# Second MLP layers of a vision tower: from plain fp32 matmuls to three products of fp32r halves

## The diff under test

All three second layers become three products: high gelu by high weight, high by low, low by high. ScalarE writes the gelu into a ring of three chunks, waits for it and copies it into fp32r (the high part); GpSimd subtracts to get the low part, six times a group in each stage. The ring makes gelu k wait for the low part of chunk k-3. In patch, the second layer is summed by feature, with the weights stationary and 512 token columns moving (30 matmuls a group), so that the copies by token and the eight transposes go; the 64 rest features come out as two halves, which VectorE adds. In mlp and last, a token tile stays stationary: a 384-column matmul (high and low weights side by side) and a 192-column one for each k and tile, and VectorE adds the two halves of the sum. The weights are split once by VectorE, in patch and (fc2, the same helper) in last. Some patch buffers are shared, the mlp stage's normalisation moves to the head of the next turn, and the statistics' aggregates come after all four tiles. The last stage gets the same second layer, ScalarE copies and GpSimd subtractions; there the subtractions stand between the power and `base`.

```diff
+def split_pair(dve, raw, pair, steps, n=0):
+    dve.tensor_copy(pair[:, :, 0, :], raw).then_inc(steps, 1)
+    dve.wait_ge(steps, n + 1)
+    return dve.tensor_tensor(pair[:, :, 1, :], raw, pair[:, :, 0, :].bitcast(F32), ALU.subtract)
...
                     if active(1):
                         wait(pe, w["done"]["ff"], w["counts"]["ff"])
                         if isinstance(i, int) and i == GROUPS:
-                            wait(pe, y_ready, 2 * (i - 1))
+                            wait(pe, gelued, KM * (i - 1))
                             keep_warm(pe, idle, ps_h[0], 14)
...
                         for k in range(KM):
-                            if k < 2:
-                                wait(pe, y_ready, 2 * (i - 1))
-                            else:
-                                wait(pe, gelued, KM * (i - 1) + k - 1)
+                            wait(pe, gelued, KM * (i - 1) + k - 1)
                             packed_layer(pe, ps_h[k % 2][:, :], w["ff1_high"], w["ff1_low"], xT, span(k, P)).then_inc(hidden, 1)
-                        for t in range(TILES):
-                            wait(pe, y_copied, TILES * (i - 1) + t - 1)
-                            for k in range(KM):
-                                if t == 0:
-                                    wait(pe, gelued, KM * (i - 1) + k + 1)
-                                last = pe.matmul(ps_y[t % 2][:, 0:DIM], hT[:, k, span(t, P)], w["ff2"][:, k, :],
-                                                 start=(k == 0), stop=(k == KM - 1))
-                            last.then_inc(y_summed, 1)
...
+                        pe.wait_ge(ff2_split, 3)
+                        wait(pe, y_ready, 2 * (i - 1))
+                        pair = w["ff2_pair"]
+                        def low_products(k):
+                            wait(pe, h_low, KM * (i - 1) + k + 1)
                             for c in range(2):
-                                last = pe.transpose(ps_h[c][:, span(t, P)], y[:, t, feature_cols(c)], w["ident"][:, :])
-                        last.then_inc(y_turned, 1)
+                                cols = pair[:, k, 0, 0:P] if c == 0 else ff2_rest[:, k, :, :].rearrange("p a n -> p (a n)")
+                                last = pe.matmul(ps_y[c][:, :], cols, hT_low[:, k, :], start=False, stop=(k == KM - 1))
+                            return last
+                        for k in range(KM):
+                            pe.wait_ge(h_high, KM * (i - 1) + k + 1)
+                            for a in range(2):
+                                pe.matmul(ps_y[0][:, :], pair[:, k, a, 0:P], hT_high[:, k, :], start=(k == 0 and a == 0), stop=False)
+                            pe.matmul(ps_y[1][:, :], ff2_rest[:, k, :, :].rearrange("p a n -> p (a n)"), hT_high[:, k, :], start=(k == 0), stop=False)
+                            if k > 0:
+                                low_products(k - 1)
+                        low_products(KM - 1).then_inc(y_mm, 1)
...
                         for k in range(KM):
                             wait(act, hidden, KM * (i - 1) + k + 1)
-                            act.activation(hT[:, k, :], ps_h[k % 2][:, :], ACT.Gelu_apprx_tanh,
+                            wait(act, h_low, KM * (i - 1) + k + 1 - HRING)
+                            act.activation(hT[:, k % HRING, :], ps_h[k % 2][:, :], ACT.Gelu_apprx_tanh,
                                            bias=w["ff1_b"][:, k:k + 1]).then_inc(gelued, 1)
-                        for t in range(TILES):
-                            wait(act, y_summed, TILES * (i - 1) + t + 1)
-                            wait(act, y_turned, i - 1)
-                            act.activation(y[:, t, :], ps_y[t % 2][:, 0:DIM], ACT.Copy).then_inc(y_copied, 1)
-                        for c in range(2):
-                            wait(act, y_turned, i)
-                            wait(act, y_stored, 32 * (i - 1))
-                            rows, at = (slice(0, P), 0) if c == 0 else (slice(REST, P), 2)
-                            act.activation(yT[rows, at, :], ps_h[c][rows, :], ACT.Identity,
-                                           bias=w["ff2_col"][rows, c:c + 1]).then_inc(y_high, 1)
+                            if k == 0:
+                                wait(act, y_mm, i - 1)
+                            act.wait_ge(gelued, KM * (i - 1) + k + 1)
+                            act.activation(hT_high[:, k, :], hT[:, k % HRING, :], ACT.Copy).then_inc(h_high, 1)
+                        act.wait_ge(y_mm, i)
+                        wait(act, y_stored, 32 * (i - 1))
+                        act.activation(y_rest[REST:P, :], ps_y[1][0:REST, :], ACT.Identity,
+                                       bias=w["ff2_col"][0:REST, 1:2]).then_inc(rest_moved, 1)
+                        act.activation(yT[:, 0, :], ps_y[0][:, :], ACT.Identity, bias=w["ff2_col"][:, 0:1]).then_inc(y_high, 1)
+                        act.wait_ge(rest_summed, i)
+                        act.activation(yT[REST:P, 2, :], y_rest[REST:P, :], ACT.Copy).then_inc(y_high, 1)
                         wait(act, y_ready, 2 * i)
                         for a in range(2):
                             act.dma_start(y_dram[2 * (i - 1) + a], yT[:, :, span(a, PART)].bitcast(F32)).then_inc(y_stored, 16)
...
                     if active(0):
                         wait(pool, varied, i + 1)
                         pool.tensor_tensor(rstd[:, :], vare[:, :], power[:, :], ALU.pow).then_inc(rooted, 1)
+                    if active(1):
+                        for k in range(KM):
+                            pool.wait_ge(h_high, KM * (i - 1) + k + 1)
+                            pool.tensor_tensor(hT_low[:, k, :], hT[:, k % HRING, :], hT_high[:, k, :].bitcast(F32),
+                                               ALU.subtract).then_inc(h_low, 1)
+                    if active(0):
                         for t in range(TILES):
                             wait(pool, normed, TILES * i + t + 1)
-                            pool.tensor_tensor(xg[:, t, :], xn[:, t, :], w["ln_g"][:, :], ALU.mult).then_inc(gained, 1)
+                            pool.tensor_tensor(xr[:, t, :], xr[:, t, :], w["ln_g"][:, :], ALU.mult).then_inc(gained, 1)
...
-                    wait(dve, normed, TILES * i)
+                    wait(dve, placed, TILES * i)
...
+                        for n, chunks in enumerate((slice(0, TILES), slice(TILES, KM))):
+                            split_pair(dve, ff2_raw[n], w["ff2_pair"][:, chunks, :, :], ff2_step, n).then_inc(ff2_split, 1)
+                        dve.wait_ge(ff2_split, 2)
+                        dve.tensor_copy(ff2_rest[:, :, :, :], w["ff2_pair"][:, :, :, P:DIM].bitcast(F32)).then_inc(ff2_split, 1)
...
                     if active(1):
-                        for c in range(2):
-                            wait(dve, y_high, 2 * (i - 1) + c + 1)
-                            if c == 0:
-                                dve.scalar_tensor_tensor(yT[:, 1, :], ps_h[0][:, :], w["ff2_col"][:, 0:1], yT[:, 0, :].bitcast(F32),
-                                                         ALU.add, ALU.subtract).then_inc(y_ready, 1)
-                            else:
-                                dve.scalar_tensor_tensor(yT[0:REST, 2, :], ps_h[1][REST:P, :], w["ff2_col"][REST:P, 1:2],
-                                                         yT[REST:P, 2, :].bitcast(F32), ALU.add, ALU.subtract).then_inc(y_ready, 1)
+                        dve.wait_ge(rest_moved, i)
+                        dve.tensor_tensor(y_rest[REST:P, :], ps_y[1][REST:P, :], y_rest[REST:P, :], ALU.add).then_inc(rest_summed, 1)
+                        dve.wait_ge(y_high, 2 * (i - 1) + 1)
+                        dve.scalar_tensor_tensor(yT[:, 1, :], ps_y[0][:, :], w["ff2_col"][:, 0:1], yT[:, 0, :].bitcast(F32),
+                                                 ALU.add, ALU.subtract).then_inc(y_ready, 1)
+                        dve.wait_ge(y_high, 2 * i)
+                        dve.wait_ge(rest_summed, i)
+                        dve.tensor_tensor(yT[0:REST, 2, :], y_rest[REST:P, :], yT[REST:P, 2, :].bitcast(F32),
+                                          ALU.subtract).then_inc(y_ready, 1)
...
-                        wait(pe, gelued, KM * i)
                         for t in range(TILES):
                             wait(pe, added, TILES * (i - 1) + t - 1)
-                            layer(pe, ps_f[t % 2][:, 0:DIM], [hT[:, k, span(t, P)] for k in range(KM)],
-                                  [w["ff2"][:, k, :] for k in range(KM)]).then_inc(summed, 1)
+                            for k in range(KM):
+                                if t == 0:
+                                    pe.wait_ge(h_high, KM * (i - 1) + k + 1)
+                                pe.matmul(ps_f[t % 2][:, 0:2 * DIM], hT_high[:, k, span(t, P)],
+                                          w["ff2_pair"][:, k, :, :].rearrange("p a n -> p (a n)"), start=(k == 0), stop=False)
```

(49 more changed lines are left out.)

## The computation

```python
def ff(y):                                   # 192 -> 768 -> 192
    return gelu_tanh(y @ ff1_w + ff1_b) @ ff2_w + ff2_b

x = layernorm(patches @ patch_w + patch_b) + pe
x1 = x
x = sparse_attn(ff(x)) + x1                  # ff here: "patch" stage
x = ff(x) + x                                # same ff weights: "mlp" stage
...                                          # cosine attention, router, window attention
h = h + bits * (gelu(ln(h) @ fc1_w + fc1_b) @ fc2_w + fc2_b)   # "last" stage
out = h + lra_up(select * lra_down(h))
```

## The kernel as it stood

| | |
|---|---|
| profiled execution, its own time | 1229.33 us |
| its span | 1227.5 us |
| PE busy / DVE / ACT / POOL | 1128.2 / 702.7 / 587.7 / 407.0 us |
| 40 to 200 us (patch): busy PE / DVE / ACT / POOL | 159.72 / 52.72 / 52.74 / 38.52 of 160.00 us |
| 412 to 536 us (mlp): the same | 124.00 / 63.16 / 51.06 / 19.85 of 124.00 us |
| 1050 to 1200 us (last): the same | 150.00 / 72.11 / 49.27 / 19.09 of 150.00 us |
| granted TensorE clock in those three stretches | 1.00 |
| one gelu, 128x512 (L453, L1379, L1878) | 689 ns |
| ScalarE copy of 128x512 into fp32r (L261) | 0.60 us |
| GpSimd 128x192, two tensors (L487) | 641 ns |
| first layer of one group in mlp: from one end of the second layer to the transposes | 470.5 to 477.5 us |
| start of the second layer, two mlp groups running | 462.65 and 479.32 us |
| last stage, one group: first layer starts, GpSimd's power starts, second layer starts | 1098.49, 1101.81, 1106.57 us |

### Its profile

How to read it: one execution, slowest core, us unless ns; L and a number is a source line. 1 busy time by engine, 2 the same in 40 slices (tenths; PEclk the granted TensorE clock), 3 DMA queues, 4 the chain that set the end, 5 groups by cost and what they waited for, 6 DMA issues and landing times. The chain is left out here.

```text
span 1227.5 us, 27895 instructions
## 1 busy us (share of the span) xinstructions
PE 1128.2 (92%) x10028; PEld 933.6 (76%) x10028; DVE 702.7 (57%) x1682; ACT 587.7 (48%) x1121; POOL 407.0 (33%) x581
## 2 busy tenths in 40 slices
PE   6999999699997999977999997789699997999997
PEld 6999998678885899954555555565588886989987
DVE  3332342068885464444999986656288883454542
ACT  0333323168874444433666665545378873233231
POOL 2122111147775111122544542211177772011010
PEclk8999999689999999987999999778699998999999
DMA  9723312113331111111111112554223322132231
GB/s 255 221 91 114 129 64 77 39 42 90 106 91 54 39 46 45 38 39 26 37 29 38 34 24 60 162 160 133 77 75 99 106 61 72 41 93 65 52 80 40
DMA packets 107894, 96.55 MB, mean 79 GB/s; under 512 B 21014, under 2 KB 101465, under 8 KB 106778
## 3 DMA queue, kind: packets, MB, share of 16 engines
q1 hardware_dynamic: 101402, 89.02, 25.2%
q10 hardware_dynamic: 6400, 6.29, 1.5%
HBM read 54.26 MB, written 34.73 MB: 73 GB/s over the span
## 5 line engine op out<-in xcount | busy, mean ns | idle before, releaser
L1193 POOL TENSOR_TENSOR cos_probs<-cos_probs,cos_rtotal 128x384 f32<-128x384 f32 x64 | 53.2, 832 | 80.2 <-DVE cos_rtotal L1233 79.5
L212 PE MATMUL patch_ps_patch<-front_patch_w,patch_raw 128*128 128x192 f32 x384 | 67.4, 334 | 9.9 <-DMA patch_raw<-in_patches 9.6
L212 PEld LDWEIGHTS patch_ps_patch<-front_patch_w,patch_raw 128*128 128x128 f32 x384 | 64.1, 195 | 10.9 <-DMA patch_raw<-in_patches 7.0
L212 PE MATMUL last_ps_f<-weights_fc,last_hT 128*128 128x192 f32 x384 | 67.0, 328 | 0.8 <-ACT last_hT L1878 0.8
L1379 ACT ACTIVATE mlp_hT<-mlp_ps_h,weights_ff_b 128x512 f32<-128x512 f32 x48 | 33.1, 689 | 67.9 <-PE mlp_ps_h L245 67.9
L212 PEld LDWEIGHTS last_ps_f<-weights_fc,last_hT 128*128 128x128 f32 x384 | 62.2, 190 | 2.6 <-ACT last_hT L1878 1.7
L212 PE MATMUL mlp_ps_f<-weights_ff,mlp_hT 128*128 128x192 f32 x384 | 63.9, 327 | 0.0
L429 PE MATMUL patch_ps_y<-weights_ff,patch_hT 128*128 128x192 f32 x384 | 63.7, 326 | 0.0
L543 DVE SCALAR_TENSOR_TENSOR patch_yT<-patch_ps_h,front_ff_col,patch_yT 128x512 fp32r<-128x512 f32 x8 | 6.0, 751 | 100.5 <-ACT patch_yT L465 100.5
L429 PEld LDWEIGHTS patch_ps_y<-weights_ff,patch_hT 128*128 128x128 f32 x384 | 62.8, 190 | 0.7
L212 PEld LDWEIGHTS mlp_ps_f<-weights_ff,mlp_hT 128*128 128x128 f32 x384 | 62.2, 190 | 0.3 <-ACT mlp_hT L1379 0.2
(11 more groups left out here) (275 smaller groups left out, 3113.1 us busy)
## 6 DMA issues: line engine op xcount, KB each, us to landing
patch_raw<-in_patches SPq DMA_DIRECT2D x8, 1536.0 KB, 7.4
scratch_y<-patch_yT ACTq DMA_DIRECT2D x16, 384.0 KB, 3.1
weights_part_xs<-scratch_y SPq DMA_DIRECT2D x16, 384.0 KB, 3.6
scratch_zn<-router_znT SPq DMA_DIRECT2D x16, 384.0 KB, 3.3
weights_part_xs<-scratch_zn SPq DMA_DIRECT2D x16, 384.0 KB, 3.5
ffn_res<-scratch_zb SPq DMA_DIRECT2D x16, 200.0 KB, 2.9
scratch_x<-patch_x SPq DMA_DIRECT2D x8, 384.0 KB, 3.0
tok_res<-scratch_x SPq DMA_DIRECT2D x16, 192.0 KB, 2.8
```

The lines of the kernel that those rows point to most:

```text
L212: last = pe.matmul(out, a, b, start=(n == 0), stop=(n == len(lhs) - 1))
L1193: pool.tensor_tensor(probs[:, ring, :, :], probs[:, ring, :, :], rtotal[:, ring % 2, :].unsqueeze(2).to_broadcast([P, HH, SEQ]), ALU.mult) ...
```

## Expected

The prediction took TensorE to bound all three changed stages. Its terms, -10 (patch) + 12 (mlp) + 10 (last) + 2 (fc2 split, ends), gave +14 us, shaded down to 1240 us, range 1216 to 1252.

## On the chip

Change in run time: +1.6%.

| | before | after |
|---|---|---|
| median us | 1228.84 | 1247.1 |
| profiled span us | 1227.5 | 1244.5 |
| PE busy us | 1128.2 | 1116.9 |
| POOL busy us | 407.0 | 590.7 |

The ratio is 1.0156, with a 95% interval of 1.0128 to 1.0184. TensorE works 11 us less and the kernel takes 18 us more. The page of the kernel after: the chain that ended last, and one of GpSimd's three new groups of subtractions (those of patch and mlp are as large).

The account below looks back on a forecast made before the run.

Parts of the forecast that it names:

- TensorE was full, so only its own time and new waits count: All three changed stages: TensorE is busy without a gap, so only what it does or newly waits for counts.
- Patch gains 1.3 us a group, 10 us: Patch second layer: 30 matmuls take 7.0 us against 8.68; ScalarE costs some 0.3; gain 1.3 a group, about 10 in all.
- The matmuls of mlp and last take 0.9 us less a group: Second layers of mlp and last: 24 matmul pairs take about 6.9 us against 7.8 a group.
- GpSimd becomes the path in mlp and last: Mlp and last: six GpSimd subtractions, 7.8 us by estimate, queue behind its other work and set the group's time.
- forecast 1.3: GpSimd in mlp and last: a 128x512 subtraction takes 1.3 us, an estimate interpolated from other operations.
- The 2.3 us at which the power was forecast to start: Mlp: GpSimd's power and x2b, 2.9 us, start 2.3 us after the previous second layer, ahead of the subtractions.
- Last loses 10 us: Last: power starts 3.3 us into the turn, low parts done at 12.1; 1.2 us a group, 10 us lost.
- Mlp loses 12 us: Mlp: last low part at 13.0 us, three tiles follow; a group takes about 18.2 us against 16.7, 12 lost.
- 2 us for all ends and for splitting fc2: Whole kernel: splitting the fc2 weights and the stages' ends cost perhaps 2 us.

## Afterwards

### Why the direction was right, and where the size was not

The kernel got slower because each group of mlp and last now needs six GpSimd subtractions of 1.29 us, which end later than TensorE needs them; with them cut to half the columns the loss was gone (1217.4 us against 1247.1).

**TensorE was full, so only its own time and new waits count: held.** It was busy 124.00 of 124.00 us in mlp before; in the kernel after it stands still for 1.5 us in a steady mlp turn and for about 1 us in a last turn.

**Patch gains 1.3 us a group, 10 us: held, a little low.** The second layer went from 8.68 to 6.89 us, the turn from 24.35 and 24.75 in alternation to 22.8, and the stages up to mlp ended 12.4 us earlier. There GpSimd's six subtractions run beside a turn of 22.8 us in which it had room.

**The matmuls of mlp and last take 0.9 us less a group: held.** A token tile went from 1.95 to 1.73 us.

**GpSimd becomes the path in mlp and last: held, and it is the main cause.** A 128x512 subtraction takes 1.29 us (forecast 1.3) and six take 7.5. In mlp they queue behind a power of 1.0 us and a sum of 1.84, and the last low part comes 12.6 us after the turn's start, with 5.4 us of tiles behind it: 18.0 us a turn against 16.7. The 2.3 us at which the power was forecast to start has no row behind it (before, 471.97 less 470.5 is 1.5); it came true at 2.2, as VectorE now has a second addition and all four aggregates ahead of it. With the subtraction cut to half its columns, and every wait, matmul and copy kept, the kernel took 1217.4 us in place of 1247.1, less than the 1228.8 before. With ScalarE's copy cut to half its columns it took 1245.7, so ScalarE's new work is not it. With six gelu buffers in place of three it took 1248.4, so the ring is not it either: the same wait stood elsewhere. The Trainium skill, GPSIMD Engine Reference, section 3.1 Elementwise — side-by-side cycle accounting, puts a GpSimd `tensor_tensor` at about 2.6 cycles an element, measured at 4497 ns for 2048 in fp32. That is 2.20 ns an element, and the traces agree in slope: 1.29 us for 512 columns and 0.74 for 256 differ by 2.15 ns a column.

**Last loses 10 us: it lost 8.5.** Its turn grew by 0.95 us where 1.2 was forecast. The forecast had slipped: low parts at 12.1 us against a first tile's end at 10.0, less three quicker tiles (0.7), is 1.4; it took off the gain of four. The power starts 2.6 us into the turn and not 3.3, and the low parts are done at 11.2: VectorE's statistics of the four tiles, now in one go, take 1.6 us where they took 2.2.

**Mlp loses 12 us: the step that missed; it lost 19.6.** The steady turn was right (18.2 forecast, 18.0 measured), but the sum took all eight turns for steady ones. The first lost nothing. The second and third took 21.5 and 22.9 us, where they took 16.8 and 16.6 before: 11.0 us lost. The next four lost 5.3, and 3.2 lie at the stage's end, where the prediction had 2 us for all ends and for splitting fc2. In the second and third turn VectorE also folds gains into the next stage's weights. Beside the busy GpSimd the fold's second pair takes 3.1 and 3.5 us, the subtractions 8.0 and 8.2 in place of 7.5, and the normalisation comes only after the fold: about 5 us of longer stops ahead of the transposes. Behind them TensorE is busy throughout, but at a granted clock of 0.84 and 0.77, part of the time at the lower of its two levels (1.2 and 2.4 GHz), and the same work takes 3.5 us more. With the normalisation put back ahead of the fold, the stops ahead of the transposes were those of a steady turn, but the fold then held up VectorE's additions behind them: the turns took 20.1 and 22.2 us and the kernel 1242.3. So the order decides where the fold is paid for, and only 2.1 us of the 8.5 over two steady turns went with it.

**What it did not see at all:** the normalisation in mlp and last takes 5.0 to 5.7 us for its four operations, against 2.7 to 2.8 in mlp before, because GpSimd is now busy throughout. In mlp this is a second chain nearly as long as the queue of subtractions. In the steady turns the queue ends last: TensorE's weight load for the last low part waits 0.21 to 0.23 us after all else has come, so that by estimate the normalisation alone would hold the turn at 17.8 us. No run separates the two: with the subtraction halved the normalisation fell too, from 5.6 to 3.9 us, and two kernels that moved the bias sum behind the subtractions took 1298 and 1295 us, since that sum also frees the tile for the next load.

In all: the forecast's terms summed to +14 us and were shaded to 1240; the medians differ by 18.3 us (1247.1), the profiled spans by 17.0. Against +14 that is 7.6 more in mlp and 1.3 in the stages between, less 2.4 in patch, 1.5 in last and the 2 set aside for splitting fc2 and the ends, which these stretches already hold.

### What to carry to other kernels

When work is split so that TensorE's part shrinks, write down the queue of each helper engine for one turn, in its order and with what frees its first and last item, and compare the sum with the turn: here 1.0 + 1.8 + 7.5 us of GpSimd, started 2.2 us late and followed by 5.4 us of matmuls, made 18.0 in a turn that had been 16.7, while the same subtractions in a turn of 22.8 us held nothing up. A ring wait that shows in the trace is not yet a cause: lengthening the ring moved it. Count the turns in which an engine has extra work separately from the steady ones, and the time that a lower clock adds behind a stop separately from the stop.

### What the runs showed of the hardware that was not expected

- A VectorE `tensor_scalar` of 128x192 in fp32 takes 0.37 us alone and has a median of 1.34 us while GpSimd subtracts (median duration 1.29), and 0.79 while GpSimd's subtractions take 0.74. Each operation thus takes about one of GpSimd's. The Trainium skill, SBUF — State Buffer, section Who interferes with whom, says that `tensor_scalar` can enter a mode in which it contends with GpSimd for a shared port pair, that the first to issue holds the pair for the whole instruction, and that the other blocks; these numbers fit that.
- fp32r matmuls follow each other every 0.23 us at 512 columns, and a 384-column and a 192-column one together take 0.29 us (1.73 us for six pairs).
- The granted clock is 1.00 in mlp turns in which TensorE stops for 1.0 us in the first layer and 0.5 ahead of the transposes, and 0.92 and 0.85 in the two turns with stops of 2.1 and 2.6 us in the first layer and 1.7 and 1.8 ahead of the transposes. It is 1.00 again in a turn with four stops of 1.1, 0.4, 0.5 and 1.4 us (the second, with the normalisation ahead of the fold).
- The clock also moves single turns from run to run: the first turn of last took 17.9 us at a granted clock of 1.00 in the kernel after, and 19.5 at 0.91 with the normalisation of mlp put ahead of the fold, an edit that leaves last as it is. Differences of 1.6 us between two traces can be no more than this.
